# A Macaron block with a two-expert mixture: 23 instead of 24 expert blocks in each half, and ScalarE's wait for the constants placed behind its first two transposes' copies

## The chip, the core and the metric

The kernel runs on one core of one Trainium2 chip. The metric is the device time of one execution, in microseconds (us). The names used for the engines are PE (TensorE), ACT (ScalarE), DVE (VectorE), POOL (GpSimd) and SP (SyncE, which here issues DMAs and waits).

## The reference

Input is x of 8 x 512 tokens of 128 numbers. Three stages run one after the other, each added to x:

```
x = x + 0.5 * ffn(layernorm(x))
x = x + attention(layernorm(x))        # 16 heads of 8
x = x + 0.5 * ffn(layernorm(x))        # the same weights again

ffn(x): logits = x @ Wg                       # 8 experts
        the two best experts of a token, softmax over their two logits
        sparse = sum over the two: weight * (relu(x @ W1[e] + b1[e]) @ W2[e] + b2[e])
        shared = relu(x @ Ws1 + bs1) @ Ws2 + bs2
        out    = sparse + shared
```

W1[e] is 128 x 512, W2[e] is 512 x 128, all in float32. A token goes to exactly two experts, so 4096 tokens give 8192 rows of expert work, split unevenly over 8 experts.

## The kernel before

Every engine's program is written by hand as its own sequence, with semaphores between them. Work goes in blocks of BLK = 512 tokens. NSH = 8 blocks carry the shared part, and NEX blocks carry the expert rows.

**Routing (first half).** DVE normalizes a block of tokens into `xn`, PE transposes it into a PSUM bank (L229, recorded at L227), ACT copies the transpose to `xT_hi` (`act_turned`, L359 to L362), DVE forms `xT_lo` (L640), PE makes the logits, DVE picks the two best experts (`dve_top`), PE counts, and DVE computes for every row where it goes (`dve_place`, ends in `row_i`, L538). POOL then scatters the block's rows to the DRAM buffer `sorted_rows` with 8 indirect DMAs (`pool_scatter`, L762 to L770). Each expert owns a region there. Two blocks are routed ahead (AHEAD = 2), the other six beside the shared blocks.

POOL's first scatter also waits for `pads_in` (L765): one DMA of SP (L1285) that fills PAD_BLOCKS blocks behind the regions with rows that stand for no token. SP issues it behind the loads of the inputs and 14 loads of constants (L1268 to L1281, semaphore `const_in`). DVE waits for all constants in `dve_shared_weights` (L627), after the two blocks routed ahead. ACT waits for them before everything (L1354).

**Expert blocks.** Each of the NEX blocks belongs to one expert. Blocks that no expert needs are given the last expert and rows of padding, and are computed like the others. `sp_blocks` loads W1, the 512 rows and W2 (three DMAs). For a block PE does 4 transposes of x, 24 matmuls of 512 columns and 4 transposes of y. ACT does the bias, ReLU and high parts, DVE the low parts and the copy to `y_rows` (L712, L714). POOL in step k makes `w2_lo` of block k (L783), then sends the results of block k - 3 to `expert_rows` with 4 indirect DMAs (`send`, L787 to L793). DVE may write `y_rows` only when the sends of two blocks earlier have landed (`stored`, L709).

`steps` (L42) runs a body over all blocks: some first steps and last steps are written out, the middle is a hardware loop of two blocks per turn. Before, the loop ends at `count - 2`. In the first half POOL also clears buffers for the attention in its last two expert steps (L807, L813), and the attention starts when SP's `sp_pick` has waited for all sends (L854) and loaded `picked`.

**Second half.** Two shared blocks come first, then the NEX expert blocks, then six shared blocks, beside which DVE adds the expert results (L756). `sp_pick` again waits for all sends.

Of the kernel before, what the change touches and what calls it, by code (L numbers as in the profile page):

```python
# [54 lines left out]
def macaron(nc, x_in, Wq, bq, Wk, bk, Wv, bv, Wo, bo, Wg, W1, b1, W2, b2, Ws1, bs1, Ws2, bs2, out):  # L55
# [5 lines left out]
    TOP = 2  # L61
# [4 lines left out]
    SUB = BLK // P  # L66
    FC = F // P
    NSH = T // BLK
    NEX = TOP * T // BLK + E
    REGION = T + BLK  # L70
    PAD = E * REGION
    PAD_BLOCKS = NEX - TOP * T // BLK
    ROWS = PAD + PAD_BLOCKS * BLK
    LOGBLK = BLK.bit_length() - 1
    G = 4
# [17 lines left out]
    with ctx:  # L93
# [196 lines left out]
        def pe_blocks(pe, s, count, routed, beside=None, lo=0, after=None):  # L290
# [62 lines left out]

            if routed:
                turn_x(0, 0, 0)
            steps(pe, lo, count + 2, lo if beside else 4, lo if beside else count - 2, body)


        def act_turned(act, s, t, before, o):  # L359
# [4 lines left out]
        def act_route(act):  # L364
            def beside(k, place):
                if k + AHEAD < NSH and place == 0:
                    act_turned(act, rt[0], k + AHEAD, 0, bank[:, T_BANK, :])

            for k in range(-AHEAD, 0):
                beside(k, 0)  # L370
            return beside

        def act_gates(act, s):
# [13 lines left out]
        def act_blocks(act, s, f, count, routed, beside=None, lo=0):  # L387
            def expert(k):
                at_k = slice(k, k + 1) if isinstance(k, int) else bass.ds(k, 1)
                return act.value_load(blk_e[0:1, at_k], min_val=0, max_val=E - 1)  # L390

            def x_hi(k, par):
                act.wait_ge(s["x_ps"], k + 1)
                wait(act, s["h_ps"], FC * (k - 1))
                act.activation(xb_hi[:, par, :], bank[:, T_BANK, :], ACT.Copy).then_inc(s["x_hi"], 1)

            def relu(k, c, e):
                bias = bs1_col[:, c:c + 1] if e is None else b1_col[:, bass.ds(e * FC + c, 1)]
                act.wait_ge(s["h_ps"], FC * k + c + 1)
                act.activation(bank[:, H_BANK + c, :], bank[:, H_BANK + c, :], ACT.Relu, bias=bias)\  # L400
                   .then_inc(s["relu"], 1)

            def hi(k, c):
                act.wait_ge(s["relu"], FC * k + c + 1)
                wait(act, s["h_used"], FC * (k - 1) + c + 1)
                act.activation(h_hi[:, c, :], bank[:, H_BANK + c, :], ACT.Copy).then_inc(s["h_hi"], 1)  # L406

            def y(k, par):
                e = expert(k) if routed else None
                bias = bs2_col[:, 0:1] if e is None else b2_col[:, bass.ds(e, 1)]  # L410
                act.wait_ge(s["h_used"], FC * (k + 1))
                wait(act, s["rows_ps"], k - 1)
                act.activation(yT[:, par, :], bank[:, O_BANK + par, :], ACT.Identity, bias=bias)\
                   .then_inc(s["yT"], 1)

            def body(k, par, half):
                if exists(k - lo, count - lo):
                    e = expert(k) if routed else None
                    for c in range(FC):
                        if beside:  # L420
                            beside(k, c)
                        relu(k, c, e)
                        if c == 1 and routed and exists(k + 1, count):
                            x_hi(k + 1, 1 - par)
                        hi(k, c)
                if exists(k - 1 - lo, count - lo):
                    y(k - 1, 1 - par)

            if routed:
                act.wait_ge(rt[f]["blk"], 1)  # L430
                x_hi(0, 0)
            steps(act, lo, count + 1, lo if beside else 4, lo if beside else count - 2, body)


        def tile(k, j=0):
# [226 lines left out]
        def dve_blocks(dve, s, count, routed, beside=None, lo=0):  # L662
# [78 lines left out]
            if routed:  # L741
# [1 line left out]
                w1_low(0, 0)  # L743
                x_lo(0, 0)
                results(0, 0, 0)
            steps(dve, lo, count + 2, lo if beside else 4, lo if beside else count - 2, body)

        def dve_combine(dve, s, t, par, half, i):

# [30 lines left out]
        def pool_blocks(pool, s, count):  # L780
            def w2(k, par):
                pool.wait_ge(s["w2_hi"], k + 1)
                pool.tensor_tensor(w2_lo[:, par, :, :].rearrange("p c d -> p (c d)"), w2_raw[:, par, :],  # L783
                                   w2_hi[:, par, :, :].rearrange("p c d -> p (c d)").bitcast(F32), ALU.subtract)\
                    .then_inc(s["w2_lo"], 1)

            def send(k, par, half):  # L787

                pool.wait_ge(s["rows"], 2 * (k + 1))
                alone(pool)  # L790
                for j in range(SUB):
                    pool.indirect_dma_start(ys, bass.IndirectOffsetOnAxis(ap=result_i[:, par, j:j + 1], axis=0),  # L792
                                            y_rows[:, par, j, 0:D], None).then_inc(s["stored"][par], 16)  # L793

            def body(k, par, half):
                if exists(k, count):
                    w2(k, par)
                if exists(k - 3, count):
                    send(k - 3, 1 - par, half - 2 + par)
                if s is ex[0] and isinstance(k, int) and k < count:  # L800

                    if k == 0:
                        pool.wait_ge(sh[0]["h_ps"], FC * NSH)
                    if k in (2, 3):
                        return
                    g = k if k < 2 else k - count + 4
                    pool.memset(k_st[:, g, :, :].bitcast(F32), 0.0).then_inc(at["init"], 1)  # L807

                    if g == 1:
                        pool.memset(v_st[:, :, :, :, :], 0.0).then_inc(at["init"], 1)  # L810
                    if g == 3:
                        pool.wait_ge(at["init"], 4)
                        pool.memset(v_st[:, :, :, :, HD], 1.0).then_inc(at["init"], 1)  # L813

            steps(pool, 0, count + 3, 4, count - 2, body)


        def sp_blocks(sp, s, f, count):
# [26 lines left out]
            sp.wait_ge(rt[f]["filled"], 16 * E)  # L845
            for p in range(2):
                sp.wait_ge(rt[f]["scattered"][p], 16 * 2 * NT // 2)
            steps(sp, 0, count, 2, count, body)

        def sp_pick(sp, f, b, par):  # L850

            if isinstance(b, int) and b < 2:
                for p in range(2):
                    sp.wait_ge(ex[f]["stored"][p], 16 * SUB * NEX // 2)  # L854
            else:
                sp.wait_ge(rt[f]["combined"], 2 * QT * (b - 1))
                alone(sp)
            per = 2 * QT * P
            rows = slice(b * per, (b + 1) * per) if isinstance(b, int) else bass.ds(b * per, per)
            sp.dma_start(picked[:, par, :, :, :].rearrange("p q j d -> p q (j d)"),  # L860
                         ys[rows, :].rearrange("(q p j) d -> p q (j d)", p=P, j=2)).then_inc(rt[f]["picked"][par], 16)
# [489 lines left out]

        @block.scalar
        def _(act):
            act.wait_ge(const_in, 16 * LOADS)  # L1354
            act_blocks(act, sh[0], 0, NSH, False, act_route(act))
            act_gates(act, rt[0])
            act_blocks(act, ex[0], 0, NEX, True)
# [48 lines left out]
```

## Time and profile before

| what | value |
|---|---|
| device time, three runs | 1139.04, 1141.47 and 1261.47 us, median 1141.47 |
| span of the profiled execution | 1140.7 us |
| PE busy | 976.6 us, 86% |
| DVE busy | 865.0 us, 76% |
| ACT busy | 718.0 us, 63% |
| POOL busy | 451.5 us, 40% |
| routing and shared blocks, first half | about 0 to 122 us |
| 24 expert blocks, first half | 127 to 319 us |
| attention (and routing for the second half) | 320 to 912 us |
| 24 expert blocks, second half | 918 to 1100 us |
| last shared blocks and the sum | 1088 to 1141 us |

The busy share is an average over stages that have different limits. POOL has the lowest share, but its work lies only in the routing and expert stages. How each stage is limited is read from that stage's own rows.

### The profile page before, as it was taken

What the parts mean: (1) busy time and instruction counts of PE and PEld (TensorE: products, weight loads), DVE (VectorE), ACT (ScalarE), POOL (GpSimd) and SP (SyncE); (2) the same over time, 40 slices, a digit from 0 to 9 for tenths busy, and PEclk for the clock granted to TensorE, in tenths of its full rate; (3) what the DMA queues carried; (4) which work ended last, traced back from release to release, by engine and by line L of the source; (5) the groups of instructions that cost most, each with busy time, mean ns of one, the idle gap of its engine ahead of it and who ended that gap; (6) DMA issues with size and microseconds to landing.
All of it is one profiled execution on the core that took longest, in us unless ns stands there. A gap on an engine that the chain in (4) does not pass through costs nothing. (4 is left out here: it accounts for less than half of the span.)

```text
span 1140.7 us, 19415 instructions
## 1 busy us (share of the span) xinstructions
PE 976.6 (86%) x4928; PEld 635.5 (56%) x4928; DVE 865.0 (76%) x1967; ACT 718.0 (63%) x1252; POOL 451.5 (40%) x453
## 2 busy tenths in 40 slices
PE   1699689999525999999999899999997589999995
PEld 1577467777403444555554445555543467777774
DVE  3687589999525877888797678878872579999858
ACT  0266468888411466666666476766665368888874
POOL 2777358888820000100311112130302617888840
PEclk9999889999856899999999899999999689999998
DMA  6113344555113313031412204131100344545325
GB/s 182 40 48 124 109 115 151 150 156 164 48 58 97 108 34 101 24 108 34 126 32 66 83 23 120 34 108 34 53 3 20 113 138 149 150 148 159 114 82 173
DMA packets 88897, 107.68 MB, mean 94 GB/s; under 512 B 14777, under 2 KB 53817, under 8 KB 88825
## 3 DMA queue, kind: packets, MB, share of 16 engines
q1 hardware_dynamic: 78584, 85.74, 25.7%
q0 software_dynamic: 10240, 21.12, 5.5%
q8 instruction: 27, 0.44, 0.2%
q14 instruction: 46, 0.37, 0.1%
HBM read 63.99 MB, written 42.24 MB: 93 GB/s over the span
## 5 line engine op out<-in xcount | busy, mean ns | idle before, releaser
L1023 ACT ACTIVATE sb_probs<-banks 128x512 f32<-128x512 f32 x512 | 289.6, 598 | 168.0 <-PE banks L931 159.3
L1086 DVE TENSOR_REDUCE sb_nmax<-banks 128x2 f32<-128x1024 f32 x256 | 305.2, 1217 | 28.7 <-PE banks L920 22.6
L931 PE MATMUL banks<-sb_xb,sb_xT 128*128 128x512 f32 x512 | 236.6, 464 | 7.6 <-ACT sb_probs L1023 6.3
L792 POOL DMA_INDIRECT expert_rows<-sb_y_rows,sb_result_i x192 | 204.9, 1067 | 52.4 <-issue 52.0
L920 PE MATMUL banks<-sb_xT,sb_xb 128*128 128x512 f32 x512 | 197.3, 426 | 21.5 <-DVE sb_nmax L1086 20.4
L703 DVE TENSOR_TENSOR sb_h_lo<-banks,sb_h_hi 128x512 fp32r<-128x512 f32 x256 | 170.5, 686 | 46.3 <-ACT sb_h_hi L406 44.9
L931 PEld LDWEIGHTS banks<-sb_xb,sb_xT 128*128 128x128 f32 x512 | 97.5, 191 | 155.3 <-ACT sb_probs L1023 136.2
L406 ACT ACTIVATE sb_h_hi<-banks 128x512 fp32r<-128x512 f32 x256 | 153.6, 600 | 15.5 <-PE banks L294 3.1
L467 POOL TENSOR_SCALAR sb_vare<-sb_mv 128x4 f32<-128x4 f32 x24 | 6.1, 254 | 364.6 <-DVE sb_mv L460 364.5
L400 ACT ACTIVATE banks<-banks,sb_b_col 128x512 f32<-128x512 f32 x192 | 127.6, 665 | 32.9 <-PE banks L294 20.0
L943 PE MATMUL banks<-sb_probs,sb_v_st 128*32 128x512 f32 x1024 | 138.2, 612 | 6.2 <-ACT sb_ctx_raw L1028 3.9
L920 PEld LDWEIGHTS banks<-sb_xT,sb_xb 128*128 128x128 f32 x512 | 100.9, 200 | 56.1 <-DVE sb_nmax L1086 35.3
L769 POOL DMA_INDIRECT sorted_rows<-sb_y_rows,sb_row_i x64 | 62.5, 976 | 97.4 <-DVE sb_row_i L538 80.2
L292 PE MATMUL banks<-sb_xb,sb_w_hi 128*128 128x512 f32 x192 | 89.7, 467 | 11.9 <-DVE sb_w_lo L687 5.5
L783 POOL TENSOR_TENSOR sb_w_lo<-sb_w_raw,sb_w_hi 128x512 fp32r<-128x512 f32 x48 | 62.4, 1299 | 56.5 <-DVE sb_w_hi L693 55.6
L293 PE MATMUL banks<-sb_xb,sb_w_hi 128*128 128x512 f32 x192 | 77.5, 404 | 0.0
L294 PE MATMUL banks<-sb_xb,sb_w_lo 128*128 128x512 f32 x192 | 77.2, 402 | 0.0
L292 PE MATMUL banks<-sb_h_hi,sb_w_hi 128*128 128x512 f32 x192 | 76.2, 397 | 0.6 <-POOL sb_w_lo L783 0.6
L294 PE MATMUL banks<-sb_h_hi,sb_w_lo 128*128 128x512 f32 x192 | 75.8, 395 | 0.0
L293 PE MATMUL banks<-sb_h_lo,sb_w_hi 128*128 128x512 f32 x192 | 75.3, 392 | 0.0
L769 POOL DMA_INDIRECT sorted_rows<-sb_xn,sb_row_i x64 | 62.5, 977 | 24.1 <-issue 17.9
L400 ACT ACTIVATE banks<-banks,sb_bs_col 128x512 f32<-128x512 f32 x64 | 42.4, 662 | 26.0 <-PE banks L294 25.7
(169 smaller groups left out, 1567.9 us busy)
## 6 DMA issues: line engine op xcount, KB each, us to landing
sb_w_raw<-in_L_ffn_W_dram SPq DMA_DIRECT2D x96, 256.0 KB
sb_x_rows<-sorted_rows SPq DMA_DIRECT2D x48, 260.0 KB
sb_picked<-expert_rows SPq DMA_DIRECT2D x16, 512.0 KB, 4.8
sb_xb<-q_stacks SPq DMA_DIRECT2D x32, 192.0 KB
sb_xT<-k_stacks SPq DMA_DIRECT2D x128, 48.0 KB
sorted_rows<-sb_no_tokens SPq DMA_DIRECT2D x16, 260.0 KB, 2.8
q_stacks<-sb_qk_hi SPq DMA_DIRECT2D x14, 256.0 KB
k_stacks<-sb_qk_hi SPq DMA_DIRECT2D x14, 256.0 KB
```

Source lines behind the costliest of these rows:

```text
L292: pe.matmul(o, wh, xh, start=first, stop=False)
L293: pe.matmul(o, wh, xl, start=False, stop=False)
L294: return pe.matmul(o, wl, xh, start=False, stop=last)
L400: act.activation(bank[:, H_BANK + c, :], bank[:, H_BANK + c, :], ACT.Relu, bias=bias)\
L406: act.activation(h_hi[:, c, :], bank[:, H_BANK + c, :], ACT.Copy).then_inc(s["h_hi"], 1)
L703: dve.tensor_tensor(h_lo[:, c, :], bank[:, H_BANK + c, :], h_hi[:, c, :].bitcast(F32), ALU.subtract)\
L792: pool.indirect_dma_start(ys, bass.IndirectOffsetOnAxis(ap=result_i[:, par, j:j + 1], axis=0), y_rows[:, par, j, 0:D], None).then_inc(s["s ...
L920: mm = pe.matmul(bank[:, S_BANK + j % 4, :], q_st[:, g, qt * P:(qt + 1) * P], k_st[:, g, r, :], start=True, stop=True)
L931: pe.matmul(bank[:, ST_BANK + s % 2, :], k_st[:, g, r, kt * P:(kt + 1) * P], q_st[:, g, :], start=True, stop=True).then_inc(at["st_ps"], 1)
L943: mm = pe.matmul(heads(bank, r, RP)[:, CTX_BANK, :], v_st[:, par, kt, g * R + r, :], probs[:, (R * q + r) % RING, :], start=kt == 0, stop= ...
L1023: act.activation(probs[:, s % RING, :], bank[:, ST_BANK + s % 2, :], ACT.Exp).then_inc(at["probs"], 1)
L1086: dve.tensor_reduce(nmax[:, g % 2, r - 1:r + 1, qt], bank[:, slot2:slot2 + 2, :], AX.X, ALU.max, negate=True).then_inc(at["s_read"], 1)
```

## The change

Three things. First, NEX is computed as (8192 + 8 * 511) // 512 = 23 instead of 16 + 8 = 24. Eight experts with n_e rows each need the sum of ceil(n_e / 512) blocks, and that sum is at most 23 for any routing. PAD_BLOCKS, the size of `sorted_rows` and the padding DMA follow: 7 blocks instead of 8. Second, since 23 is odd, the loops end at LOOP_END = 20 instead of 22, so that steps 20, 21 and 22 are written out, and waits that divided NEX by two are changed. Third, ACT's wait for `const_in` moves from the start of its program to the end of `act_route`, after the two copies for the blocks routed ahead.

```
-    NEX = TOP * T // BLK + E
+
+    NEX = (TOP * T + E * (BLK - 1)) // BLK
     REGION = T + BLK
     PAD = E * REGION
     PAD_BLOCKS = NEX - TOP * T // BLK
+    LOOP_END = 4 + (NEX - 6) // 2 * 2
...
-            steps(pe, lo, count + 2, lo if beside else 4, lo if beside else count - 2, body)
+            steps(pe, lo, count + 2, lo if beside else 4, lo if beside else LOOP_END, body)
...
             for k in range(-AHEAD, 0):
                 beside(k, 0)
+            act.wait_ge(const_in, 16 * LOADS)
             return beside
...
-                    if k in (2, 3):
+                    if 2 <= k < count - 2:
                         return
                     g = k if k < 2 else k - count + 4
...
-            steps(pool, 0, count + 3, 4, count - 2, body)
+            steps(pool, 0, count + 3, 4, LOOP_END, body)
...
-            steps(sp, 0, count, 2, count, body)
+            steps(sp, 0, count, 2, 2 + (count - 2) // 2 * 2, body)
...
-                    sp.wait_ge(ex[f]["stored"][p], 16 * SUB * NEX // 2)
+                    sp.wait_ge(ex[f]["stored"][p], 16 * SUB * ((NEX + 1 - p) // 2))
...
         def _(act):
-            act.wait_ge(const_in, 16 * LOADS)
             act_blocks(act, sh[0], 0, NSH, False, act_route(act))
```

ACT and DVE get the same new loop end as PE.

The first place is the start of ACT's program (`sb_xT` is `xT_hi`, `xT_ps` says that PE has transposed). Before:

```order
L1352 UNCONDITIONAL_BRANCH [waits barrier_Pool_Activation_PE_DVE_SP_release]
L362 ACT_TABLE_LOAD [waits xT_ps_route0]
L362 ACTIVATE sb_xT<-banks 128x512 [waits const_in]
L362 ACTIVATE sb_xT<-banks 128x512 [waits xT_ps_route0] x2
L400 ACTIVATE banks<-banks,sb_bs_col 128x512 [waits h_ps_shared0]
```

And in the changed kernel:

```order
L1355 UNCONDITIONAL_BRANCH [waits barrier_Pool_Activation_PE_DVE_SP_release]
L364 ACT_TABLE_LOAD
L364 ACTIVATE sb_xT<-banks 128x512 [waits xT_ps_route0] x2
L364 ACTIVATE sb_xT<-banks 128x512 [waits xT_ps_route0,const_in]
L403 ACTIVATE banks<-banks,sb_bs_col 128x512 [waits h_ps_shared0]
```

The wait for the constants moved from the first copy to the third, and the table load waits for nothing.

The second place is the end of POOL's expert steps in the first half, from the loop's closing branch on. Before:

```order
L48 COMPARE_AND_BRANCH
L783 TENSOR_TENSOR sb_w_lo<-sb_w_raw,sb_w_hi 128x512
L792 DMA expert_rows<-sb_y_rows,sb_result_i 9217x128 x4
L807 MEMSET sb_xT 128x2048
L783 TENSOR_TENSOR sb_w_lo<-sb_w_raw,sb_w_hi 128x512
L792 DMA expert_rows<-sb_y_rows,sb_result_i 9217x128 x4
L807 MEMSET sb_xT 128x2048
L813 MEMSET sb_v_st 128x128
L792 DMA expert_rows<-sb_y_rows,sb_result_i 9217x128 x12
```

And in the changed kernel, where the loop has run two blocks less:

```order
L48 COMPARE_AND_BRANCH
L786 TENSOR_TENSOR sb_w_lo<-sb_w_raw,sb_w_hi 128x512
L795 DMA expert_rows<-sb_y_rows,sb_result_i 9217x128 x4
L786 TENSOR_TENSOR sb_w_lo<-sb_w_raw,sb_w_hi 128x512
L795 DMA expert_rows<-sb_y_rows,sb_result_i 9217x128 x4
L810 MEMSET sb_xT 128x2048
L786 TENSOR_TENSOR sb_w_lo<-sb_w_raw,sb_w_hi 128x512
L795 DMA expert_rows<-sb_y_rows,sb_result_i 9217x128 x4
L810 MEMSET sb_xT 128x2048
L816 MEMSET sb_v_st 128x128
L795 DMA expert_rows<-sb_y_rows,sb_result_i 9217x128 x12
```

One written-out step (one `w_lo` and four sends) came in ahead of the two that hold the memsets. The 12 sends behind the last step stand as they did.

## Rows read from the trace of the kernel before

**Rows 1.** The page: span and the 40 slices of POOL

```profile
span 1140.7 us, 19415 instructions
...
POOL 2777358888820000100311112130302617888840
```

**Rows 2.** Timeline of the start: start us, length us, engine, line, operation, [idle before <-releaser]

```profile
9.83 1.28 ACT L362 ACT_TABLE_LOAD   x1 [9.69 <-PE banks L227]
...
12.62 0.38 DVE L460 BATCH_NORM_AGGREGATE sb_mv<-sb_bn 128x2 f32<-128x6 f32 x4
...
16.48 0.42 SPq L1285 DMA_DIRECT2D sorted_rows<-sb_no_tokens  x1
21.37 0.60 ACT L362 ACTIVATE sb_xT<-banks 128x512 fp32r<-128x512 f32 x1 [10.26 <-DMA sb_bo_rows<-in_L_attn_bo_dram]
22.00 0.69 DVE L640 TENSOR_TENSOR sb_xT<-banks,sb_xT 128x512 fp32r<-128x512 f32 x1 [9.01 <-ACT sb_xT L362]
...
29.79 0.17 DVE L538 CAST sb_row_i<-sb_row_f 128x8 uint32<-128x8 f32 x1
...
30.92 1.22 POOL L769 DMA_INDIRECT sorted_rows<-sb_xn,sb_row_i  x1 [5.45 <-DVE sb_row_i L538]
```

**Rows 3.** DMA issues, 0 to 60 us: count, KB each, median us from issue to landing

```profile
sorted_rows<-sb_no_tokens SPq DMA_DIRECT2D x1, 2080.0 KB, 10.6
...
sb_bk_col<-in_L_attn_bk_dram SPq DMA_DIRECT2D x1, 0.5 KB, 2.1
```

**Rows 4.** Busy time by windows; the last columns are PEclk, DMA share, GB/s

```profile
18.00:20.00 2.00, 0.00 (x0) 0.00 (x0) 0.00 (x0) 0.00 (x0) 0.00 (x0) 1.00 0.98 192
20.00:22.00 2.00, 0.00 (x0) 0.00 (x0) 0.00 (x0) 0.60 (x1) 0.00 (x0) 1.00 0.99 360
...
26.00:28.00 2.00, 0.02 (x1) 0.03 (x2) 1.75 (x19) 0.00 (x0) 0.00 (x0) 1.00 0.04 16
```

**Rows 5.** Waits, 32 to 120 us: who waited for whom: us, times, longest

```profile
POOL sorted_rows L769 <- issue: 17.9, 59, 0.3
POOL sorted_rows L769 <- DVE sb_row_i L538: 5.5, 1, 5.5
```

**Rows 6.** Timeline: last scatter of the first half, SP's first expert load

```profile
118.69 0.96 POOL L769 DMA_INDIRECT sorted_rows<-sb_xn,sb_row_i  x1 [0.30 <-issue]
...
122.82 0.37 SPq L828 DMA_DIRECT2D sb_w_raw<-in_L_ffn_W_dram  x1
```

**Rows 7.** Timeline, second half's routing: `row_i` and POOL's first scatter behind it

```profile
887.67 0.17 DVE L538 CAST sb_row_i<-sb_row_f 128x8 uint32<-128x8 f32 x1
888.13 1.12 POOL L769 DMA_INDIRECT sorted_rows<-sb_y_rows,sb_row_i  x1 [2.53 <-DVE sb_row_i L538]
```

**Rows 8.** Waits, 165 to 290 us, expert blocks of the first half

```profile
POOL expert_rows L792 <- issue: 20.2, 75, 0.3
...
PEld banks L292 <- DVE sb_w_lo L687: 0.2, 1, 0.2
```

**Rows 9.** Timeline of DVE: two `result_i` rows of each half's expert blocks

```profile
184.34 0.16 DVE L712 CAST sb_result_i<-sb_result 128x4 uint32 x1
...
292.38 0.16 DVE L712 CAST sb_result_i<-sb_result 128x4 uint32<-128x4 f32 x1
...
955.04 0.16 DVE L712 CAST sb_result_i<-sb_result 128x4 uint32 x1
...
1076.99 0.16 DVE L712 CAST sb_result_i<-sb_result 128x4 uint32<-128x4 f32 x1
```

**Rows 10.** Timeline: the end of the first half's expert blocks

```profile
301.98 1.83 POOL L807 MEMSET sb_xT<- 128x2048 f32 x1
...
318.05 0.96 POOL L792 DMA_INDIRECT expert_rows<-sb_y_rows,sb_result_i  x1 [0.30 <-issue]
...
320.37 0.94 SPq L860 DMA_DIRECT2D sb_picked<-expert_rows  x2
```

**Rows 11.** Timeline: the end of the second half's expert blocks

```profile
1090.94 0.17 DVE L712 CAST sb_result_i<-sb_result 128x4 uint32<-128x4 f32 x1 [4.32 <-issue]
...
1098.81 0.97 POOL L792 DMA_INDIRECT expert_rows<-sb_y_rows,sb_result_i  x1 [0.31 <-issue]
```

**Rows 12.** Windows around the first expert block (PEclk third from the end)

```profile
126.00:128.00 2.00, 0.53 (x3) 0.56 (x4) 0.57 (x1) 0.00 (x0) 0.00 (x0) 0.50 0.85 241
136.00:138.00 2.00, 1.74 (x8) 1.44 (x9) 1.97 (x7) 1.89 (x4) 0.00 (x0) 1.00 0.08 20
```

**Rows 13.** Instructions of line 294 (min/median/max ns), expert blocks' first product

```profile
L294 PE MATMUL banks<-sb_xb,sb_w_lo x192: 388/394/632, 131.1 to 1080.0; 128*128 128x512 f32 x192
```

More of the change, by code:

```diff
@@ L68, in macaron @@
     NSH = T // BLK
-    NEX = TOP * T // BLK + E
+    NEX = (TOP * T + E * (BLK - 1)) // BLK
     REGION = T + BLK
@@ L72, in macaron @@
     PAD_BLOCKS = NEX - TOP * T // BLK
+    LOOP_END = 4 + (NEX - 6) // 2 * 2
     ROWS = PAD + PAD_BLOCKS * BLK
@@ L355, in pe_blocks @@
                 turn_x(0, 0, 0)
-            steps(pe, lo, count + 2, lo if beside else 4, lo if beside else count - 2, body)
+            steps(pe, lo, count + 2, lo if beside else 4, lo if beside else LOOP_END, body)
         def act_turned(act, s, t, before, o):
@@ L370, in act_route @@
                 beside(k, 0)
+            act.wait_ge(const_in, 16 * LOADS)
             return beside
@@ L431, in act_blocks @@
                 x_hi(0, 0)
-            steps(act, lo, count + 1, lo if beside else 4, lo if beside else count - 2, body)
+            steps(act, lo, count + 1, lo if beside else 4, lo if beside else LOOP_END, body)
         def tile(k, j=0):
@@ L745, in dve_blocks @@
                 results(0, 0, 0)
-            steps(dve, lo, count + 2, lo if beside else 4, lo if beside else count - 2, body)
+            steps(dve, lo, count + 2, lo if beside else 4, lo if beside else LOOP_END, body)
         def dve_combine(dve, s, t, par, half, i):
@@ L803, in body @@
                         pool.wait_ge(sh[0]["h_ps"], FC * NSH)
-                    if k in (2, 3):
+                    if 2 <= k < count - 2:
                         return
@@ L813, in body @@
                         pool.memset(v_st[:, :, :, :, HD], 1.0).then_inc(at["init"], 1)
-            steps(pool, 0, count + 3, 4, count - 2, body)
+            steps(pool, 0, count + 3, 4, LOOP_END, body)
         def sp_blocks(sp, s, f, count):
@@ L847, in sp_blocks @@
                 sp.wait_ge(rt[f]["scattered"][p], 16 * 2 * NT // 2)
-            steps(sp, 0, count, 2, count, body)
+            steps(sp, 0, count, 2, 2 + (count - 2) // 2 * 2, body)
         def sp_pick(sp, f, b, par):
@@ L853, in sp_pick @@
                 for p in range(2):
-                    sp.wait_ge(ex[f]["stored"][p], 16 * SUB * NEX // 2)
+                    sp.wait_ge(ex[f]["stored"][p], 16 * SUB * ((NEX + 1 - p) // 2))
             else:
@@ L1353, in _ @@
         def _(act):
-            act.wait_ge(const_in, 16 * LOADS)
             act_blocks(act, sh[0], 0, NSH, False, act_route(act))
```

## The prediction

> **What bounds the kernel now.** I read the page first, then the timeline of the first 31 us, then the waits and timelines of the routing stage and of both expert stages, and last the two places where an expert stage ends. The page shows POOL busy in only 40% of the span, but its slices stand at 7 and 8 tenths where the routing and the expert blocks run [rows 1]. What is missing to ten tenths there is the gap between two indirect DMAs, so the average hides that POOL is full in these stages.
>
> At the start ACT sits on the constants. PE has transposed the first block by 9.7 us and ACT loads its table at 9.83, but its first copy runs only at 21.37, released by the last constant. DVE waits 9.01 us for that copy, and the first row indices are ready at 29.79 + 0.17 = 29.96 [rows 2]. POOL starts the first scatter at 30.92 and from there waits for nobody: its idle time up to 120 us is 59 gaps of 0.3 us that nothing released, beside the one wait for the first indices [rows 5]. The last scatter is issued at 118.69, and SP's first expert load follows at 122.82, once it has landed [rows 6]. So from 30.92 to 122.82 the path is POOL's queue: the expert blocks start when 64 scatters are through, whatever PE and DVE do meanwhile.
>
> In the expert stage POOL again waits for nothing but its own gaps, 75 of them, while PE waits 0.2 us for DVE's weights in 125 us [rows 8]. POOL and PE are both full and run in step. The period comes from DVE's `result_i` rows: 184.34 to 292.38 is 16 blocks, 6.75 us each. In the second half 955.04 to 1076.99 is 18 blocks, 6.78 us each [rows 9]. At the end of the stage POOL is behind: in the first half it still has 12 sends to issue after its last memset at 301.98, the last at 318.05, and SP picks the results up at 320.37 [rows 10]. In the second half DVE waits 4.32 us until old sends have landed, at 1090.94, before it gets to the shared blocks behind, and the last send is at 1098.81 [rows 11]. Both stage ends hang on POOL's queue, so they move with it.
>
> **The change, part by part.** *One block less in each half.* It takes from the middle of the stage one `w2_lo`, four sends, 32 matrix instructions on PE and what belongs to them on ACT and DVE. Since POOL, PE and DVE run in step, all lose one period and the backlog at the end stays what it was: the listing shows the same 12 sends behind the same two memsets. That is 6.75 us in the first half and 6.78 in the second, 13.5 together. As bounds I take 6.5 and 7.0 for each: two neighbouring blocks are not equally long, and an odd number leaves the shorter or the longer one over.
>
> *One written-out step more, on every engine.* Its instructions are those of the loop's body. The sends of a written-out step cost no more than those in the loop (0.96 with gaps of 0.30) [rows 10]. I take nothing for it. What would show otherwise is a wait on no one in steps 20 to 22; the same steps' cover is the full POOL queue, about 15 us deep at the end of the first half.
>
> *ACT's wait moved.* ACT's first copy no longer waits for 21.37. The table load runs earlier, and the transpose is there at 9.7. DVE however is still at its statistics of the second block, which end at 12.62 + 0.38 = 13.00 [rows 2]. So `xT_lo` starts at 13.0 instead of 22.0, and the whole chain up to the indices moves by 9.0, to about 21.0. `dve_shared_weights` then asks for the constants at about 30, long after 21.4, so it waits for nothing. ACT's third copy waits on the constants too, later still. Behind ACT's moved wait nothing else is queued that is needed earlier.
>
> What is late next is the padding. POOL's first scatter waits for the DMA that SP issues at 16.48 [rows 2], and this DMA took 10.6 us to land [rows 3], at 27.1. Before, that was hidden behind the indices at 29.96. Now it comes last. The change also makes it one eighth smaller. A tiny load took 2.1 us [rows 3], so I scale the remaining 8.5 us: 1.06 us less, landing at 26.0. Bounds: nothing saved (27.1) and the whole 10.6 scaled (25.8). From release to POOL's first indirect DMA I find 0.96 us at the start (29.96 to 30.92) [rows 2] and 0.29 us later (887.84 to 888.13) [rows 7]. I take 0.6, between them, and keep both. The first scatter is then at 26.6 and **the gain is 30.92 - 26.6 = 4.3 us**, not 9.0, with bounds 2.8 and 4.8. Since POOL had no waits behind that point, and the indices of all later blocks come 9 us sooner, the 4.3 us arrive whole at the first expert load. The eight fills of the regions that SP issues meanwhile hang on DVE and move by 9, so they are not in the way.
>
> The Trainium skill, page "DMA: Bandwidth & Descriptors", section "Anatomy of one DMA", prices a DMA of the GpSimd path at about 2.0 us plus its bytes over 436 GB/s. By that the padding of 1.86 MB would take an estimated 6.3 us and land at 22.8, the start would give about 7.5 us and the kernel would take 1120.5 us. The trace does not agree for this DMA: 10.6 us for 2.13 MB.
>
> **The sum.** 6.75 + 6.78 + 4.3 = 17.8 us. The profiled span is 1140.7 [rows 1], so the span becomes 1122.9. The median of the three runs, 1141.47, lies 0.8 above the span. That gives **1123.7 us**, a ratio of 0.984. The bounds of the terms add up to 15.8 and 18.8; with the 2.4 us between the two close runs of before, this case alone ranges from 1121.0 to 1126.5.
>
> **The rivals.**
>
> *The padding doesn't hold POOL back.* If it landed before the indices, at 21.0, the start would give its full 9.0: 22.5 in all, 1119.0 us. Against it: the DMA engines were 0.98 and 0.99 busy from 18 to 22 us and went quiet only in the slice of 26 to 28 [rows 4], and nothing in the change issues that DMA earlier. For it: only if the landing that the trace shows is not what the semaphore shows. 0.09.
>
> *The padding lands faster, at the rate of its best stretch.* 360 GB/s [rows 4] would move 1.86 MB in 5.2 us; with 2.1 us of landing that is 23.8, the scatter starts at 24.4, the gain is 6.5, in all 20.0, 1121.5 us. Against it: the earlier loads whose packets stand ahead of it are all still there. 0.08. The skill's rule above is the same rival at its own price.
>
> *The start gives nothing.* Something that did not move holds the first expert load. 13.5 us remain, 1128.0 us. Against it: the 4.1 us from last scatter to first load are mostly the scatter's landing. 0.09.
>
> *One half's block is covered.* If an end of a stage hangs on something other than the queue, one period is lost: 1130.5 us. Against it stand the waits for sends at both ends [rows 10, 11]. 0.07.
>
> *Slower: the matrix clock stays low for longer.* PE will end its shared blocks 9 us earlier and start the expert blocks only 4.3 earlier, so it idles about 5 us more. Before, the granted clock was 0.50 (1.2 GHz) in the slice of 126 to 128 and 1.00 (2.4 GHz) again from 136 [rows 12]. A matmul took up to 632 ns against 394 [rows 13], so a block of 24 at the lower level costs 5.7 us more. If the longer idle kept the clock low for 3.1 further blocks the gain would be gone, and 7.1 blocks would make it 2% slower. Against it: the clock had already fallen before, and came back under the first block's work. 0.04. The skill's page "TensorE: Matmul & The Clock Gate", section "The HAM clock gate", says that the gate has two states and that activity releases the throttle, so a longer idle adds nothing once the clock is down. The trace agrees as far as the clock came back.
>
> **How the numbers follow.** My forecast has 0.63, the rivals 0.09, 0.08, 0.09, 0.07 and 0.04. The range from 1118.5 to 1129.0 takes in the forecast and the first three rivals and leaves out 0.11. A measurement of this kernel can tell about 2% from no change, so faster means below 1118.6. The forecast lies within 2%, 5 us short of that. Only the first rival sits on the line: counting it and a little of the next gives 0.11 for faster. The last rival beyond 7 blocks gives 0.02 for slower. The rest, 0.87, is within 2%.
>
> **What would show it.** In the changed profile: ACT's first copy at about 10 and DVE's `xT_lo` at 13.0; `row_i` at 21; POOL's first scatter near 26.6, released by the padding DMA and not by DVE; SP's first expert load near 118.5; 23 `result_i` rows in each half with the period unchanged at 6.75 to 6.8; `picked` of the first half near 309.3; the granted clock back at 1.00 some 10 us after the first transposes. The prediction is wrong if POOL's first scatter starts at 21 to 22, if POOL shows new waits between its scatters, or if the period of the written-out steps is longer than the loop's.

## The result, and the profile after

| what | before | changed |
|---|---|---|
| median of the timed runs | 1142.13 us (four runs, one of them 1261.47) | 1122.45 us (1115.14 to 1123.19, four runs) |
| ratio | | 0.984, 95% interval 0.9815 to 0.9864 |
| the pair measured once more, later | 1135.12 us | 1121.36 us (six runs), ratio 0.9878, interval 0.9853 to 0.9903 |
| span of the profiled execution | 1140.7 us | 1121.4 us |

The forecast was 1123.7 us, a ratio of 0.984 and a change within 2%, which is what was measured. One run of the kernel before, 1261.47 us, was a slow execution; without it the median before is 1141.47. Against that the gain is 19.0 us in the first measurement. In the second it is 13.8, and the 17.8 forecast lies between them. The two profiled executions differ by 19.3 us.

The page of the changed kernel, span and POOL's slices, which answer to [rows 1]:

```profile
span 1121.4 us, 19017 instructions
...
POOL 2777348888710000101302013130303616888840
```

POOL stands at 7 and 8 tenths in the same stages as before. The timeline of the start of the changed kernel (columns as in [rows 2]):

```profile
9.67 0.60 ACT L364 ACTIVATE sb_xT<-banks 128x512 fp32r<-128x512 f32 x1 [7.59 <-PE banks L229]
...
12.90 0.66 DVE L643 TENSOR_TENSOR sb_xT<-banks,sb_xT 128x512 fp32r<-128x512 f32 x1
...
16.55 0.42 SPq L1288 DMA_DIRECT2D sorted_rows<-sb_no_tokens  x1
...
20.66 0.17 DVE L541 CAST sb_row_i<-sb_row_f 128x8 uint32<-128x8 f32 x1
...
25.45 1.23 POOL L772 DMA_INDIRECT sorted_rows<-sb_xn,sb_row_i  x1 [9.12 <-DMA sorted_rows<-sb_no_tokens]
```

ACT copies 11.7 us earlier and the indices come 9.1 us earlier (20.66 against 29.79). POOL's first scatter comes only 5.47 us earlier, at 25.45, and what releases it is the padding DMA. Then POOL waits for no one but its own gaps, as in [rows 5]. The waits of the changed kernel, 26 to 116 us; the 9.1 us is the first scatter's wait again:

```profile
POOL sorted_rows L772 <- issue: 17.9, 59, 0.3
...
POOL sorted_rows L772 <- DMA sorted_rows<-sb_no_tokens: 9.1, 1, 9.1
```

The last scatter and the first expert load in the timeline of the changed kernel, which answer to [rows 6]:

```profile
113.03 0.95 POOL L772 DMA_INDIRECT sorted_rows<-sb_xn,sb_row_i  x1 [0.31 <-issue]
117.16 0.36 SPq L831 DMA_DIRECT2D sb_w_raw<-in_L_ffn_W_dram  x1
```

The expert blocks keep their period for most of the stage. In the timeline of DVE ten blocks of the changed kernel take 247.40 - 179.90 = 67.5 us, 6.75 each, as in [rows 9]:

```profile
179.90 0.16 DVE L715 CAST sb_result_i<-sb_result 128x4 uint32 x1
...
247.40 0.16 DVE L715 CAST sb_result_i<-sb_result 128x4 uint32 x1
```

The waits of the changed kernel between 165 and 285 us give POOL nothing but its gaps, 70 of them, as in [rows 8]:

```profile
POOL expert_rows L795 <- issue: 19.0, 70, 0.3
```

The ends of the two expert stages, in the timeline. Between them stands the first expert load of the second half; before, it stood at 912.83. The rows answer to [rows 10, 11]:

```profile
306.37 0.96 POOL L795 DMA_INDIRECT expert_rows<-sb_y_rows,sb_result_i  x1 [0.30 <-issue]
...
308.61 0.94 SPq L863 DMA_DIRECT2D sb_picked<-expert_rows  x2
...
899.45 0.36 SPq L831 DMA_DIRECT2D sb_w_raw<-in_L_ffn_W_dram  x1
...
1072.03 0.17 DVE L715 CAST sb_result_i<-sb_result 128x4 uint32<-128x4 f32 x1 [4.33 <-issue]
...
1079.88 0.97 POOL L795 DMA_INDIRECT expert_rows<-sb_y_rows,sb_result_i  x1 [0.30 <-issue]
```

With these the 19.3 us divide by stage:

| stretch | before | changed | gained |
|---|---|---|---|
| start to first expert load | 122.82 | 117.16 | 5.66 |
| 24 or 23 blocks, first load to `picked` | 197.55 | 191.45 | 6.10 |
| attention, `picked` to first load of half 2 | 592.46 | 590.84 | 1.62 |
| 24 or 23 blocks, first load to last send | 185.98 | 180.43 | 5.55 |
| last send to the end | 41.89 | 41.52 | 0.37 |

Up to the first expert load the start gave more than the 4.3 us forecast. Each expert stage gave less than one period, and 1.6 us came from a stage in which nothing was changed. The experiments ask whether POOL's first scatter sets the start, what decides when the padding lands, what a block is worth, and which of these differences are only scatter between executions.

### The profile page after: what moved, and what is told of

It is laid out like the page before. It is cut to its first block and busy times, and to the rows that moved or that the text cites. A ratio compares the mean times of both kernels' runs of the same rounds, so it can differ in the third digit from the quotient of the medians.

```text
span 1121.4 us, 19017 instructions
## 1 busy us (share of the span) xinstructions
PE 959.7 (86%) x4864; PEld 622.4 (55%) x4864; DVE 850.1 (76%) x1941; ACT 706.3 (63%) x1232; POOL 440.6 (39%) x443
## 5 line engine op out<-in xcount | busy, mean ns | idle before, releaser
L795 POOL DMA_INDIRECT expert_rows<-sb_y_rows,sb_result_i x184 | 196.8, 1070 | 50.3 <-issue 49.9
L706 DVE TENSOR_TENSOR sb_h_lo<-banks,sb_h_hi 128x512 fp32r<-128x512 f32 x248 | 165.4, 686 | 44.9 <-ACT sb_h_hi L409 44.2
L409 ACT ACTIVATE sb_h_hi<-banks 128x512 fp32r<-128x512 f32 x248 | 148.7, 599 | 13.7 <-PE banks L296 1.8
L403 ACT ACTIVATE banks<-banks,sb_b_col 128x512 f32<-128x512 f32 x184 | 122.5, 666 | 30.7 <-PE banks L296 19.6
L294 PE MATMUL banks<-sb_xb,sb_w_hi 128*128 128x512 f32 x184 | 85.7, 466 | 11.0 <-DVE sb_w_lo L690 5.5
L786 POOL TENSOR_TENSOR sb_w_lo<-sb_w_raw,sb_w_hi 128x512 fp32r<-128x512 f32 x46 | 59.8, 1300 | 57.8 <-DVE sb_w_hi L696 57.1
L295 PE MATMUL banks<-sb_xb,sb_w_hi 128*128 128x512 f32 x184 | 74.5, 405 | 0.0
L296 PE MATMUL banks<-sb_xb,sb_w_lo 128*128 128x512 f32 x184 | 74.1, 403 | 0.0
L294 PE MATMUL banks<-sb_h_hi,sb_w_hi 128*128 128x512 f32 x184 | 73.2, 398 | 0.1
L296 PE MATMUL banks<-sb_h_hi,sb_w_lo 128*128 128x512 f32 x184 | 73.0, 397 | 0.0
L295 PE MATMUL banks<-sb_h_lo,sb_w_hi 128*128 128x512 f32 x184 | 72.3, 393 | 0.0
```

The costliest lines, as they stand in the source:

```text
L294: pe.matmul(o, wh, xh, start=first, stop=False)
L295: pe.matmul(o, wh, xl, start=False, stop=False)
L296: return pe.matmul(o, wl, xh, start=False, stop=last)
L706: dve.tensor_tensor(h_lo[:, c, :], bank[:, H_BANK + c, :], h_hi[:, c, :].bitcast(F32), ALU.subtract)\
```

## The experiments

All kernels are edits of the changed kernel. Each group of runs had its own runs of the kernel before on its chip: median 1139.24 us for the first four kernels, 1137.0 for the next four, 1135.12 for the last two. A gain below is against that median. The 95% interval of a ratio reaches 1.7 to 3.4 us to either side, so differences of one or two microseconds between two medians say little.

**The blocks alone.** ACT's wait goes back to the start, 23 blocks stay.

```
             for k in range(-AHEAD, 0):
                 beside(k, 0)
-            act.wait_ge(const_in, 16 * LOADS)
...
         def _(act):
+            act.wait_ge(const_in, 16 * LOADS)
```

> The changed kernel with ACT's wait for the constants put back in front of everything (23 blocks and 7 blocks of padding stay). My theory: the indices come at 29.96 again and hide the padding, which lands near 25; POOL's first scatter goes from 25.45 back to 30.9 and the whole kernel ends 5.5 us later, near 1128. Rival A (the moved wait gives its full 9 us, and the blocks give less): 1131. Rival B (the start gives nothing to the end): 1122.5.

Measured: 1126.15 us, ratio 0.9882 (0.9859 to 0.9904), a gain of 13.1. That is 1.9 us below the 1128 expected, and nearer to it than to either rival. The timeline of POOL and the DMA issues of this kernel:

```profile
30.76 1.23 POOL L771 DMA_INDIRECT sorted_rows<-sb_xn,sb_row_i  x1 [5.45 <-DVE sb_row_i L540]
```

```profile
sorted_rows<-sb_no_tokens SPq DMA_DIRECT2D x1, 1820.0 KB, 9.4
...
sb_bo_rows<-in_L_attn_bo_dram SPq DMA_DIRECT2D x1, 64.0 KB, 5.3
```

The first scatter is back at its old place with its old releaser. So the scatter's move comes from ACT's wait and not from the smaller padding. The padding alone landed 1.2 us faster (9.4 against 10.6), hidden behind the indices.

**The wait alone.** 24 blocks again, the wait stays moved.

```
-    NEX = (TOP * T + E * (BLK - 1)) // BLK
+    NEX = TOP * T // BLK + E
```

> The changed kernel with NEX = 24 again (8 blocks of padding, loop end 22), ACT's wait stays moved. My theory: two blocks come back, 6.1 to 6.8 us each, and the padding of 2080 KB lands in 10.6 us as before, so the first scatter starts near 27.4 instead of 25.45, 1.9 us later: in all 14 to 15.5 us more, 1136.5 to 1138. Rival: the padding's faster landing in the changed kernel (8.6 us) came from the moved wait and not from its size; then it lands in about 8.6 us here too, the scatter starts near 25.5, and the time is 1134.5 to 1136.

Measured: 1136.2 us, ratio 0.9967 (0.9952 to 0.9982), a gain of 3.0. Its timeline and DMA issues:

```profile
25.95 1.22 POOL L772 DMA_INDIRECT sorted_rows<-sb_xn,sb_row_i  x1 [9.77 <-DMA sorted_rows<-sb_no_tokens]
```

```profile
sorted_rows<-sb_no_tokens SPq DMA_DIRECT2D x1, 2080.0 KB, 9.4
...
sb_bo_rows<-in_L_attn_bo_dram SPq DMA_DIRECT2D x1, 64.0 KB, 4.6
```

The same 2080 KB landed in 9.4 us instead of 10.6, and the scatter came at 25.95, where I had expected 27.4. So the rival was right in part: some of the faster landing is not the size. The time, 1136.2, lies between the two ranges. The 3.0 of this kernel and the 13.1 of the one before add up to 16.1. The kernel with both parts, timed beside them with a different loop end (next but one), gained 15.6. So the two parts add. But the 3.0 us (2.1 to 5.5 by the interval) are less than the 5.1 us by which the first expert load came earlier (117.75 against 122.82); "What the runs show together" comes back to this.

**The padding first.** The zero fill and the padding DMA are issued right behind the loads of x, ahead of the constants.

```
+            sp.wait_ge(dve_const, 1)
+            sp.dma_start(zero_dram, ...).then_inc(pads_in, 16)
+            sp.wait_ge(pool_const, POOL_CONSTS)
+            sp.dma_start(xs[PAD:ROWS, :]..., no_tokens...).then_inc(pads_in, 16)
             column = lambda v: v.rearrange("(p o) -> p o", o=1)
...
             for to, of in loads: ...            # the constants
-            (the same four statements)
             sp.wait_ge(pads_in, 32)
```

> The changed kernel with SP's two fills (zeros and padding) issued right behind the load of x, ahead of the 14 loads of constants. My theory: the padding was what held POOL, so it lands near 18 to 20, the first scatter starts at 21.1, just behind the indices, and the kernel ends 4.3 us earlier, near 1118. Rival A: the constants, now behind 1.8 MB of padding, land after 30 and hold DVE and ACT; POOL still leads, but the shared blocks start later and the indices of the third block come too late for POOL: between 1119 and 1124. Rival B: the padding is not what POOL waits for, nothing changes, 1122.5.

Measured: 1119.01 us, ratio 0.9814 (0.9794 to 0.9834), a gain of 20.2. Its timeline:

```profile
7.44 0.42 SPq L1277 DMA_DIRECT2D sorted_rows<-sb_no_tokens  x1
...
20.32 0.17 DVE L541 CAST sb_row_i<-sb_row_f 128x8 uint32<-128x8 f32 x1
...
21.45 1.23 POOL L772 DMA_INDIRECT sorted_rows<-sb_xn,sb_row_i  x1 [5.45 <-DVE sb_row_i L541]
```

With the padding out of the way POOL starts at 21.45, released by the indices again, and the first expert load goes to 113.28, another 3.9 us earlier. So the padding DMA held the changed kernel, and the path behind it is POOL's queue. The time lies at the lower edge of rival A's range, but what A needs did not happen: after its first scatter POOL waits for no indices up to 113 us.

**The loop's end.** Two more steps on each engine are written out.

```
-    LOOP_END = 4 + (NEX - 6) // 2 * 2
+    LOOP_END = 4 + (NEX - 6) // 2 * 2 - 2
```

> The changed kernel with LOOP_END = 18 instead of 20, so five steps are written out instead of three; nothing else differs. My theory: a written-out step costs what a step of the loop costs, 1122.5 within 1 us. Rival: code of written-out steps costs time where it is fetched; with 0.5 us a step two steps in two halves give 1124.5 or more.

Measured: 1123.61 us, ratio 0.9851 (0.9827 to 0.9875). The first load is at 117.13 and `picked` at 308.43, against 117.16 and 308.61. The expert stages took 191.30 and 179.33 us, against 191.45 and 180.43. The time is 0.1 us outside "within 1 us" and below the rival's 1124.5, and no stage is longer: these runs show no cost of written-out steps.

**The padding twice.** SP fills the same rows a second time once the first fill has landed, and POOL waits for both.

```
+            sp.wait_ge(pads_in, 32)
+            sp.dma_start(xs[PAD:ROWS, :]..., no_tokens...).then_inc(pads_in, 16)
-            sp.wait_ge(pads_in, 32)
+            sp.wait_ge(pads_in, 48)
...
-                pool.wait_ge(pads_in, 32)
+                pool.wait_ge(pads_in, 48)
```

> The changed kernel in which SP, once the padding has landed, fills the same rows a second time and POOL's first scatter waits for that too. My theory: the suspected wait is made about 7 to 9 us longer, the first scatter goes from 25.45 to 32.5 to 34.5, and every us of that arrives at SP's first expert load and at the end: 1129.5 to 1131.5. Rival (the start gives nothing to the end, something else holds the expert blocks): the first expert load and the end stay, 1122.5.

Measured: 1126.71 us, ratio 0.9905 (0.9875 to 0.9934). The timeline, and the DMA issues from 20 to 34 us:

```profile
24.22 0.39 SPq L1292 DMA_DIRECT2D sorted_rows<-sb_no_tokens  x1
...
30.82 1.23 POOL L772 DMA_INDIRECT sorted_rows<-sb_xn,sb_row_i  x1 [14.55 <-DMA sorted_rows<-sb_no_tokens]
```

```profile
sorted_rows<-sb_no_tokens SPq DMA_DIRECT2D x1, 1820.0 KB, 6.3
```

The scatter moved with the fill, to 30.82, and the first expert load to 122.47, which refutes the rival. Against the control kernel two paragraphs below, timed on the same chip, the scatter and the first load come 6.2 us later and the end 8.7 us later. The size of the delay was missed: the second fill took 6.3 us from issue to landing, not the 8.6 that I had carried over from the first. Alone in the queues it moved 380 to 404 GB/s. The Trainium skill, page "DMA: Bandwidth & Descriptors", section "Anatomy of one DMA", has a rule for a DMA of the GpSimd path that gives an estimated 6.3 us for 1.86 MB, and for this fill, which SP issued, the trace agrees. It does not for the fills issued behind the constants (7.8 to 9.4 us for the same bytes).

**22 blocks.** Some routings need 23 blocks; the routing of this input fits into 22.

```
-    NEX = (TOP * T + E * (BLK - 1)) // BLK
+    NEX = (TOP * T + E * (BLK - 1)) // BLK - 1
```

> The changed kernel with 22 blocks in each half (6 blocks of padding; for the drawn input this may leave rows of expert work out, a size for the measurement only). My theory: each half loses one more period, 13.5 us, or 12.5 if the price found so far holds, and the padding of 1560 KB lands about 1 us earlier: 1108 to 1110. Rival, the odd count costs something of its own at the ends: 22 blocks then give 15 us or more, under 1107.

Measured: 1109.34 us, ratio 0.9752 (0.9722 to 0.9781), inside the 1108 to 1110 expected. Its DMA issues:

```profile
sorted_rows<-sb_no_tokens SPq DMA_DIRECT2D x1, 1560.0 KB, 7.9
...
sb_bo_rows<-in_L_attn_bo_dram SPq DMA_DIRECT2D x1, 64.0 KB, 4.5
```

The first scatter came at 24.37, first load to `picked` took 184.78 us, and first load to last send in the second half 171.63.

**Three sends instead of four, and its control.** Both kernels fill `expert_rows` with zeros beforehand, and SP's expert loads and POOL's expert blocks wait for these fills. That holds nothing up: in the control the first expert load comes 91.6 us behind the first scatter, as everywhere. The second kernel also leaves out the fourth send of each block, and with it a quarter of the experts' results.

```
+            for b in range(18):
+                sp.dma_start(ys[b * BLK:(b + 1) * BLK, :]..., no_tokens[:, :, 0:D]).then_inc(pads_in, 16)
...                                   # the second kernel only, and its counts of `stored`
-                for j in range(SUB):
+                for j in range(SUB - 1):
                     pool.indirect_dma_start(ys, ...
```

> The control for the next run: the changed kernel in which SP also fills the result buffer with zeros near 25 to 45 us (18 small DMAs), all four sends of a block kept. Both theories: 1122.5 to 1124, since POOL waits for nothing new.

> The control with POOL sending only three of the four groups of 128 result rows of a block, so a quarter of the experts' results is left out. It tells who sets the period of an expert block. If POOL's queue leads (my theory) the period falls from 6.75 us to what PE needs, between 6.45 and 6.65, and the queue at the end of each half is 3 sends (3.8 us) shorter or gone: 1103 to 1111. Rival, PE leads and POOL only happens to be as full: the period stays at 6.75 and only the ends shrink, 3.8 us each: 1114 to 1116.

Measured: 1118.0 us for the control and 1103.14 us with three sends. The control came out 4.5 us below the 1122.5 to 1124 expected. Its attention stage took 586.9 us, the shortest of all profiles; why is not known. The three sends lie in the range of the first theory, and the rival's 1114 to 1116 is out. Two `result_i` rows of DVE, eight blocks apart, of the control:

```profile
204.35 0.16 DVE L715 CAST sb_result_i<-sb_result 128x4 uint32 x1
...
258.39 0.16 DVE L715 CAST sb_result_i<-sb_result 128x4 uint32 x1
```

And of the kernel with three sends; below them its waits from 175 to 265 us and its window of 235 to 265 us (columns: window, length, busy time of PE, PEld, DVE, ACT, POOL with counts, PEclk, DMA share, GB/s):

```profile
202.69 0.16 DVE L715 CAST sb_result_i<-sb_result 128x4 uint32 x1
...
255.03 0.16 DVE L715 CAST sb_result_i<-sb_result 128x4 uint32 x1
```

```profile
POOL sb_w_lo L786 <- DVE sb_w_hi L696: 15.7, 14, 1.3
```

```profile
235.00:265.00 30.00, 30.00 (x151) 24.03 (x150) 27.61 (x56) 27.31 (x48) 21.35 (x19) 1.00 0.46 142
```

The period is 54.04 / 8 = 6.755 us with four sends and 52.34 / 8 = 6.54 with three. POOL now waits 15.7 us for DVE's weights, and PE is busy in all of the 30 us, against 29.75 in the control. So with four sends POOL's queue sets the period, and PE stands 0.2 us behind it as the next bound. Only 0.2 us of the 1.26 that a send takes was to be had per block in the middle of a stage. At each end it gave 2.5 us more: `picked` comes 7.5 us behind the last `result_i` row instead of 10.0, and the last send of the second half 5.3 us behind it instead of 7.9.

**The two best once more.** The changed kernel and the one with the padding first, side by side on one chip, with no edit.

> The changed kernel once more, beside the next one on the same chip. Both theories expect the ratio measured before, 0.984 of the kernel before within 0.003, about 1122 us, and a first scatter near 25.5 us.

> The changed kernel with the zero fills and the padding DMA issued ahead of the constants, once more. Theory: the program follows POOL's queue from its first scatter, so the 4 us by which that scatter goes earlier (21.45 us against 25.45) stay to the end: 3.5 to 4.5 us less than the changed kernel on the same chip, about 1118 us. Rival: the matrix clock comes back no earlier and the expert stage starts as late, so that some of it is lost: 2 to 3 us less.

Measured: 1121.36 us and 1116.44 us, ratios 0.9878 (0.9853 to 0.9903) and 0.9825 (0.9798 to 0.9853). The first ratio is 0.0008 outside what was expected. The DMA issues of the changed kernel in this execution:

```profile
sorted_rows<-sb_no_tokens SPq DMA_DIRECT2D x1, 1820.0 KB, 7.8
...
sb_bo_rows<-in_L_attn_bo_dram SPq DMA_DIRECT2D x1, 64.0 KB, 3.5
```

Its first scatter came at 24.56, and that of the padding first at 21.48. The padding first is 4.9 us faster, a little more than the 3.5 to 4.5 expected. In the first group it was 4.6 faster than the kernel with the longer written-out end (1119.01 against 1123.61). It is the best of the tried versions that fit any routing.

### What the runs show together

*The start.* From POOL's first scatter to the first expert load it is 91.6 to 92.0 us in every profile, with first scatters from 21.45 to 30.92. From the first scatter on, the start is POOL's queue.

*From the first scatter to the end.* Five pairs were timed on one chip each (for the kernel before, the scatter is that of its only profile):

| earlier scatter | later scatter | scatter, us | time, us |
|---|---|---|---|
| longer written-out end | wait back | 5.3 | 2.5 |
| 24 blocks | before | 5.0 | 3.0 |
| padding first | longer written-out end | 4.0 | 4.6 |
| padding first, again | changed, again | 3.1 | 4.9 |
| control with four sends | padding twice | 6.2 | 8.7 |

Together that is 23.5 us of scatter and 23.8 us of time, about one for one. Single pairs are off by almost 3 us either way, so no single pair shows that its gain arrives whole.

*When the padding lands.* `bo_rows` is the last constant ahead of it, issued 0.95 us earlier. It reads one row of 512 bytes into all 128 partitions. The DMA issues of the changed kernel, and below them the `bo_rows` of before:

```profile
sorted_rows<-sb_no_tokens SPq DMA_DIRECT2D x1, 1820.0 KB, 8.6
...
sb_bo_rows<-in_L_attn_bo_dram SPq DMA_DIRECT2D x1, 64.0 KB, 4.5
...
sb_bv_col<-in_L_attn_bv_dram SPq DMA_DIRECT2D x1, 0.5 KB, 2.1
```

```profile
sb_bo_rows<-in_L_attn_bo_dram SPq DMA_DIRECT2D x1, 64.0 KB, 5.8
```

The times from issue to landing:

| kernel | padding KB | ACT's wait | `bo_rows` | padding | difference |
|---|---|---|---|---|---|
| before | 2080 | start | 5.8 | 10.6 | 4.8 |
| 24 blocks | 2080 | moved | 4.6 | 9.4 | 4.8 |
| wait back | 1820 | start | 5.3 | 9.4 | 4.1 |
| changed | 1820 | moved | 4.5 | 8.6 | 4.1 |
| longer written-out end | 1820 | moved | 4.7 | 8.8 | 4.1 |
| changed, again | 1820 | moved | 3.5 | 7.8 | 4.3 |
| padding twice, first fill | 1820 | moved | 3.5 | 7.8 | 4.3 |
| 22 blocks | 1560 | moved | 4.5 | 7.9 | 3.4 |

The difference follows the size, about 0.7 us for each 260 KB. The rest goes with `bo_rows`: 5.3 and 5.8 us in the two profiles with the wait at the start, 3.5 to 4.7 with the wait moved. It is this load alone, and not a queue of 14: the three column loads issued just ahead of it (`bq`, `bk`, `bv`) landed in 2.0 to 2.3 us in all these kernels. With the padding first, where no fill runs beside it, `bo_rows` takes 2.9 us. The windows from 17 to 20 us, of before, the changed kernel and the changed kernel again (columns as above), show the DMA engines just as busy each time but moving 164, 211 and 288 GB/s:

```profile
17.00:20.00 3.00, 0.00 (x0) 0.00 (x0) 0.00 (x0) 0.00 (x0) 0.00 (x0) 1.00 0.97 164
```

```profile
17.00:20.00 3.00, 0.53 (x14) 0.45 (x14) 2.72 (x22) 0.00 (x0) 0.00 (x0) 1.00 0.93 211
```

```profile
17.00:20.00 3.00, 0.54 (x14) 0.45 (x14) 2.72 (x21) 0.00 (x0) 0.00 (x0) 1.00 0.93 288
```

So `bo_rows` and the fill slow down together while both are under way. Whether the moved wait has a part in it is not shown: two executions of the changed kernel itself gave 4.5 and 3.5. No run took `bo_rows` away.

*What a block is worth.* In each row the lengths are those between the events of the table by stage above:

| blocks | half 1, to `picked` | half 2, to last send |
|---|---|---|
| 24 (two profiles) | 197.55, 198.38 | 185.98, 185.12 |
| 23 (eight profiles) | 189.70 to 191.45, mean 190.45 | 178.87 to 180.43, mean 179.49 |
| 22 (one profile) | 184.78 | 171.63 |

From 24 to 23 that is 7.5 and 6.1 us, 13.6 together. From 23 to 22 it is 5.7 and 7.9, again 13.5. Each half's blocks are alternately short and long (6.47 and 7.02 us in the changed kernel's rows of DVE), and a difference of 0.55 alone is too small for this swing of 1.8. The `result_i` rows of DVE, one for each block, divide it (means, us):

| blocks | half 1: first load to first row | first to last row | half 2: first load to first row | first to last row |
|---|---|---|---|---|
| 24 | 34.97 | 152.91 | 28.39 | 149.30 |
| 23 | 34.57 | 145.85 | 28.96 | 142.68 |
| 22 | 35.36 | 139.34 | 28.16 | 135.63 |

Between the rows one block gives 7.1 and 6.6 us from 24 to 23, and 6.5 and 7.1 from 23 to 22: the longer and the shorter one by turns. What follows the last row is the same in every kernel with four sends, 10.0 to 10.1 us to `picked` and 7.8 to 7.9 to the last send. The rest of the swing, 1.2 of the 1.8 us in the first half, lies before the first row, where the profiles of 23 blocks differ among themselves by as much (33.85 to 35.25).

In the changed kernel's own profile one block in each half took 7.27 and 7.31 us, where most other profiles have 6.4 to 6.8. PE waited there for a weight load. The waits of the changed kernel, 163 to 170 us:

```profile
PEld banks L302 <- DMA sb_w_raw<-in_L_ffn_W_dram: 1.4, 1, 1.4
```

*Attention.* With nothing changed in it, this stage took 586.9 to 594.0 us over these profiles, more than any other term varies. The two ends of this range are the control with four sends and the kernel with 22 blocks. So their times lie only 8.7 us apart, where the lengths of the expert stages give 13.5. What a block is worth is therefore read from the stages and not from the totals.

## Why the prediction was right, and where it missed

- **POOL's queue carries both stages.** Shown: by the constant 92 us from first scatter to first load, and by the three sends, which shorten the period and make POOL wait. The prediction passed over PE's 11 waits for weight loads, 3.3 us together in the view of [rows 8]; such a wait lengthened one block of each half in the changed kernel.
- **ACT at about 10, `xT_lo` at 13.0, indices at 21.** They stand at 9.67, 12.90 and 20.66.
- **The padding DMA comes last at the start, not the indices.** Shown by taking it away: with the padding first, the scatter goes to 21.45 and the releaser is DVE again. The rival with the full 9 us is what that kernel reaches; in the changed kernel it did not happen.
- **The start's 4.3 us missed.** It gave 5.66 in the first load, outside the bounds of 2.8 to 4.8. The term mis-sized is "1.06 us less, landing at 26.0". The padding took 8.6 us from issue instead of the 9.5 that this implies, and landed near 25.15. Its size gave 0.7, and the faster landing of `bo_rows` beside it 1.3, for which the sum had no term. The second part is the lag from landing to scatter: 0.3 us, the lower of the two readings, where I had taken 0.6. Of the 1.15 us by which the scatter came too early (25.45 against 26.6), 0.85 is the landing and 0.3 the lag. Another 0.2 came between the first scatter and the first load. The rival that lets the padding land faster had the right sign for this, with a gain of 6.5.
- **One block at 6.75 and 6.78.** The sum of 13.5 holds, with 13.6 over all profiles. "The backlog at the end stays what it was" holds too, by the 10.0 and 7.9 us behind the last row, and so does the reason given for the bounds: between the rows the halves gave 7.1 and 6.6. The bounds of 6.5 to 7.0 for a whole stage did not hold (7.5 and 6.1), because the sum had no term for the stretch from the first load to the first `result_i` row. The pair of executions that the table by stage compares showed 6.10 and 5.55, because both stages of that changed execution are the longest of the eight, each with a block held up by a weight load. That DVE's 4.32 us at the end of the second half are a wait for old sends is read from the code (L709); the row itself names no releaser.
- **One written-out step more costs nothing.** Writing out two further ones lengthened no stage.
- **The slower rival, the matrix clock.** The idle was there (PE has no work from 114 to 120 us, against 122 to 126 before), its price was not. The windows of the changed kernel, columns as above:

```profile
128.00:130.00 2.00, 2.00 (x7) 1.61 (x6) 1.91 (x4) 1.62 (x4) 0.00 (x0) 0.50 0.99 303
130.00:132.00 2.00, 1.94 (x8) 1.23 (x8) 1.99 (x5) 1.94 (x4) 0.00 (x0) 0.95 0.17 65
132.00:134.00 2.00, 2.00 (x13) 1.66 (x12) 1.63 (x4) 1.89 (x4) 0.73 (x1) 1.00 0.00 0
```

  The granted clock is back at 1.00 (2.4 GHz) from 132, 14.8 us after the first load, where before it was 136 and 13.2 us. From the first load to the first `result_i` the profiles of 23 blocks take 33.9 to 35.3 us, against 34.6 before, so at most 0.7 us was lost.
- **The total.** Two misses worked against each other: the start gave 1.4 us more than forecast, and the blocks of the profiled pair 1.9 us less. The attention gave 1.6 that nothing in the change explains. Between the two measurements of the same pair the gain itself moved from 19.0 to 13.8, so a total that fits within 1.3 us is partly luck. The stated band of 1121.0 to 1126.5 does not come out of its terms either: the bounds of the gain give 1122.7 to 1125.7, and half of the 2.4 us on either side makes 1121.5 to 1126.9.

## What to carry to other kernels

When a wait is moved off a path, the next thing in line is often one that was hidden by a little. Here it was a DMA that landed 3 us before it was wanted, and it kept back nearly 4 of the 9 us. Price such a DMA in two parts, its own bytes and the loads that are under way beside it, and give the second a range: here it differed by 1 us between two executions of one kernel. Then issue it earlier: moving two DMA issues ahead of 14 loads brought the missing 4 us.

Value an iteration by the sum over all places where it is taken away. A period read from the middle of a stage gave that sum, but not the share of each stage, and one pair of profiles missed it by 1.9 us.

## What the hardware showed that I had not expected

- The same fill of 1820 KB took 6.3 us alone in the queues, 8.6 and 8.7 us right behind the loads of x, and 7.8 to 9.4 us behind the constants.
- The load of one 512-byte row into 128 partitions (`bo_rows`, 64 KB) took 3.5 to 5.8 us with the fill issued 0.95 us behind it, and 2.9 us without, while the small loads ahead of it took 2.0 to 2.3 us. It was slowest in the two profiles with ACT's wait at the start. The cause stays open.
- PE had only 0.2 us of slack per expert block beside POOL, though the page of the profile gives POOL 39% and PE 86% of the span.
